# An attention layer with an adjacency: the layernorm statistics by other VectorE instructions, the maxima turned on VectorE instead of TensorE, the output projection ahead of the maxima

## The chip, the cores and the metric

The kernel runs on one core of a Trainium2 chip. The metric is the device time of one execution in microseconds (us), the median of a few; lower is better. The engines of a core run side by side and meet at semaphores: TensorE (PE) does matmuls into PSUM and loads weights for them (PEld), VectorE (DVE), ScalarE (ACT) and GpSimd (POOL) work element by element, and SyncE (SP) issues the DMAs. TensorE, VectorE and ScalarE reach PSUM; GpSimd works on SBUF alone.

## What is computed

Attention of 8 heads over 8 batches of 2048 nodes with 256 features, its scores raised by the logarithm of a dense adjacency, then an output projection with bias, a residual and a layernorm, all in float32:

```python
q = split_heads(x @ Wq.T); k = split_heads(x @ Wk.T); v = split_heads(x @ Wv.T)   # 8 heads of 32
scores = einsum('bhqd,bhkd->bhqk', q, k) / sqrt(32) + log(adj + 1e-6)[:, None]
out = einsum('bhqk,bhkd->bhqd', softmax(scores), v)
y = out.reshape(b, n, 256) @ Wo.T + bo
x = layernorm(x + y)            # over the features, eps 1e-5
```

The kernel multiplies exp(score - maximum) by adj + 1e-6 instead of adding the logarithm; the sum for the softmax comes from a column of ones beside the values.

## The kernel before

First a projection phase: 32 chunks of 512 rows of x are loaded, transposed on TensorE, split into two float16 halves and multiplied with the weights. SyncE stores the halves of q and k and the values v to DRAM, double buffered (`x_in`, `hi_st`, `lo_st`, `v_st`, all in the memory that `adjT` takes later). GpSimd has nothing to do in this phase.

Then the attention: 8 batches, each 4 chunks of 512 queries (`c`), each in 2 passes (`j`, with 4 heads, `g` is 0 or 1), each of 16 blocks (`u`), so 32 blocks a chunk and 1024 in all. The order of the work is written out by hand, engine by engine, and everything waits by semaphore counts. In block `i` TensorE does

- four score tiles of block i + 2 (line 591, `("s", i + 2, x)`), each 128 keys x 512 queries, into a ring of three PSUM banks. ScalarE takes the exponential of each: tiles 0 to 2 into SBUF (line 718), tile 3 in place (line 713);
- one maxima group (12 matmuls, line 575): raw scores of the next pass into four banks that only this group uses, which VectorE reduces to maxima (line 819). The group waits for the reduction of the group before it;
- the products with the values (line 654), which wait for the weights of the block.

The weights are the exponentials times the transposed adjacency. GpSimd does tiles 0 to 2 (lines 934 and 938), VectorE tile 3 (line 804, `weights_a`, from PSUM), and by that frees the bank. VectorE also turns the adjacency of the next chunk in 32x32 blocks (line 813, `turn_adj`), in blocks with even `u`; SyncE loads it and ScalarE adds 1e-6.

Around that stand, once or twice a chunk:

- the maxima of the next pass (`max_t`, in block 11). A last reduction gives 16 columns (line 823), TensorE transposes them (line 601) into a bank of the ring, VectorE writes a high and a low float16 half (lines 841 and 844) into `mrow`, and two DMAs (`place_maxima`, line 352) put them as two more rows under the queries;
- the output projection of the chunk before (line 607, four tiles in blocks 12 to 15 of the first pass), each tile in a bank of the ring. VectorE adds it to `y`, which holds x plus the bias (line 851), and takes the statistics (line 853). Behind the last tile seven instructions on 128x4 elements combine them (lines 858 to 868);
- GpSimd's inverse root and product for the layernorm (lines 959 and 961) in block 1 of the second pass, ScalarE's normalization in blocks 2 to 5, and the store; then x is loaded into `y` again, and GpSimd adds the bias in block 12 of the second pass (line 950). GpSimd also scales the attention by its denominators in block 7 of each pass (line 946).

A ring item waits until the item three places ahead of it in the ring has been consumed (`consumed`): tiles 0 to 2 by the exponential, tile 3 by the weights product of VectorE, a projection by the addition to `y`.

## Time and profile before

| | |
|---|---|
| median of 3 runs | 4335.52 us (4331.62 to 4350.2) |
| the profiled execution | 4346.71 us, its span 4344.9 us |
| TensorE busy, matmuls | 4105.4 us, 94% |
| VectorE busy | 3686.3 us, 85% |
| ScalarE busy | 2704.9 us, 62% |
| GpSimd busy | 3842.9 us, 88% |
| granted TensorE clock, mean | 0.975 of full speed |
| chain of work that ended last | PE 54%, POOL 25%, issue 12%, DVE 5% |

The span is the time from the first to the last instruction; the execution is 1.8 us longer. Busy shares are averages over phases with different limits: the projections end near 300 us, a prologue with the first maxima reaches to 370 us, the attention fills the rest. Matmuls are pipelined and their ends are modelled, so periods between starts tell more than busy times.

### The profile page before, as it was taken

How to read it: one execution, taken by the hardware profiler on the slowest of the kernel's cores; microseconds unless marked ns; L12 is line 12 of the kernel's file. 1: busy time of each engine (PE TensorE's matmuls, PEld its weight loads, DVE VectorE, ACT ScalarE, POOL GpSimd, SP SyncE). 2: the span in 40 equal slices, each digit the busy share in tenths (PEclk: the TensorE clock that was granted, in tenths of full speed). 3: DMA queues.
4: the chain of work that ended last, by engine and by line, in shares of the span. 5: the costliest groups of instructions: out<-in, count | busy, mean ns of one | idle time of the engine just before them, and what ended most of it. 6: DMA issues, size and time to landing. Idle time of an engine off the chain costs nothing.

```text
span 4344.9 us, 98318 instructions
## 1 busy us (share of the span) xinstructions
PE 4105.4 (94%) x31056; PEld 1351.9 (31%) x31056; DVE 3686.3 (85%) x3587; ACT 2704.9 (62%) x4805; POOL 3842.9 (88%) x2217
## 2 busy tenths in 40 slices
PE   8987999999999999999999999999999999999996
PEld 5642223222222232222232322222322322222322
DVE  5658898888888888888888898888988888889882
ACT  3324666666666666666666666666666666666664
POOL 1005999999999999999999999999999999999997
PEclk9987999999999999999999999999999999999998
DMA  6785333543345333443336333543346333453310
GB/s 212 239 244 88 62 66 75 102 81 66 60 90 101 70 66 75 93 91 59 63 82 115 67 66 71 98 90 57 60 86 109 72 61 69 99 86 66 61 42 24
DMA packets 1442777, 378.57 MB, mean 87 GB/s; under 512 B 1275216, under 2 KB 1415632, under 8 KB 1442256
## 3 DMA queue, kind: packets, MB, share of 16 engines
q1 hardware_dynamic: 1442256, 372.09, 41.6%
q8 instruction: 269, 4.41, 0.4%
q14 instruction: 252, 2.06, 0.2%
HBM read 286.39 MB, written 67.63 MB: 81 GB/s over the span
## 4 chain that ended last, share of the span: by engine, by line
PE 54%; POOL 25%; issue 12%; DVE 5%; ACT 2%; SPq 1%; DMA 1%; POOLq 0%; ACTq 0%; DVEq 0%
PE ps L654 22%; POOL pw L934 15%; PE ps L591 13%; PE ps L575 10%; POOL pw L938 8%; PE ps L533 5%; DVE mpart L819 3%; PE ps L607 3%; ACT pw L718 1%; POOL attnT L946 1%; DVE adjT L813 1%; DVE pw L804 1%; PE ps L524 1%; ACT ps L713 1%; SPq L346 0%
## 5 line engine op out<-in xcount | busy, mean ns | idle before, releaser
L934 POOL TENSOR_TENSOR pw<-pw,adjT 128x1024 f32<-128x1024 f32 x1024 | 2436.4, 2379 | 427.9 <-ACT pw L718 426.5
L819 DVE TENSOR_REDUCE mpart<-ps 128x4 f32<-128x2048 f32 x1024 | 2341.8, 2287 | 342.1 <-PE ps L575 338.0
L718 ACT ACTIVATE pw<-ps 128x512 f32<-128x512 f32 x3072 | 1711.3, 596 | 1260.8 <-PE ps L591 1253.9
L654 PE MATMUL ps<-pw,vmain 128*33 128x512 f32 x8192 | 1981.0, 602 | 29.9 <-POOL pw L934 23.4
L938 POOL TENSOR_TENSOR pw<-pw,adjT 128x512 f32<-128x512 f32 x1024 | 1322.8, 1292 | 45.5 <-ACT pw L718 45.5
L591 PE MATMUL ps<-qst,kmain 98*64 98x512 f16 x8192 | 1298.1, 391 | 36.0 <-issue 19.4
L575 PE MATMUL ps<-knat,qnat 32*128 32x512 f16 x12288 | 868.3, 386 | 115.5 <-DVE mpart L819 113.9
L591 PEld LDWEIGHTS ps<-qst,kmain 98*64 98x64 f16 x8192 | 398.0, 109 | 1209.6 <-issue 760.6
L804 DVE TENSOR_TENSOR pw<-ps,adjT 128x512 f32<-128x512 f32 x1024 | 698.7, 682 | 68.3 <-ACT ps L713 54.6
L654 PEld LDWEIGHTS ps<-pw,vmain 128*33 128x33 f32 x8192 | 456.6, 112 | 928.4 <-issue 446.0
L713 ACT ACTIVATE ps<-ps 128x512 f32<-128x512 f32 x1024 | 606.8, 593 | 98.2 <-PE ps L591 98.2
L575 PEld LDWEIGHTS ps<-knat,qnat 32*128 32x128 f16 x12288 | 230.2, 93 | 628.4 <-DVE mpart L819 452.4
L813 DVE STREAM_TRANSPOSE adjT<-adj_nat 128x512 f32<-128x512 f32 x512 | 353.8, 691 | 29.1 <-POOL pw L934 14.7
L706 ACT ACTIVATE adj_nat<-adj_nat 128x1024 f32<-128x1024 f32 x256 | 267.0, 1043 | 53.7 <-DMA adj_nat<-in_adj 38.1
L533 PE MATMUL ps<-adjT 128*128 128x512 f16 (+1 forms) x1536 | 256.8, 327 | 1.5 <-DVE adjT L773 1.5
L690 ACT ACTIVATE adjT<-ps 128x512 f16<-128x512 f32 x128 | 76.4, 597 | 170.2 <-PE ps L533 170.2
L533 PEld LDWEIGHTS ps<-adjT 128*128 128x128 f16 x1536 | 150.7, 98 | 95.6 <-issue 4.4
L783 DVE SCALAR_TENSOR_TENSOR adjT<-ps,adjT 128x512 f16<-128x512 f32 x128 | 88.6, 692 | 83.6 <-ACT adjT L690 83.6
L607 PE MATMUL ps<-woT,attnT 128*128 128x256 f32 x512 | 146.4, 410 | 11.3 <-POOL attnT L946 10.2
L607 PEld LDWEIGHTS ps<-woT,attnT 128*128 128x128 f32 x512 | 88.7, 192 | 49.7 <-ACT pw L718 24.9
L946 POOL TENSOR_TENSOR attnT<-attnT,rden 128x512 f32<-128x512 f32 x64 | 82.6, 1290 | 11.3 <-DMA rden<-rscr 11.3
L750 ACT ACTIVATE pvd_s<-ps 97x512 f32<-97x512 f32 x128 | 76.2, 595 | 23.7 <-PE ps L654 23.3
(39 smaller groups left out, 713.3 us busy)
## 6 DMA issues: line engine op xcount, KB each, us to landing
adj_nat<-in_adj SPq DMA_DIRECT2D x2048, 64.0 KB, 2.4
qk_parts<-adjT SPq DMA_DIRECT2D x128, 256.0 KB, 2.6
qst<-qk_parts SPq DMA_DIRECT2D x192, 128.0 KB, 2.9
kmain<-qk_parts SPq DMA_DIRECT2D x48, 512.0 KB, 9.1
adjT<-in_x SPq DMA_DIRECT2D x32, 512.0 KB, 4.4
v_rows<-adjT SPq DMA_DIRECT2D x32, 512.0 KB, 3.2
knat<-qk_parts SPq DMA_DIRECT2D x32, 512.0 KB, 3.7
qnat<-qk_parts SPq DMA_DIRECT2D x128, 128.0 KB, 2.7
```

The source lines that it names most:

```text
L533: mm = nc.tensor.matmul(out, left[l][k], right[r][k], start=(i == 0 and k == 0), stop=(i == len(pairs) - 1 and k == DT - 1))
L575: mm = nc.tensor.matmul(banks[:, h, :], qnat[rows, k % 2, l, t * P:(t + 1) * P], knat[rows, g, r, kc * 512:(kc + 1) * 512], start=(i == 0) ...
L591: mm = nc.tensor.matmul(bank[half * 64:half * 64 + 64, :], kmain[:, g, h, keys], qst[:, j % 2, h, :], start=True, stop=True)
L607: mm = nc.tensor.matmul(bank[:, 0:D], attnT[:, k % 2, g, t * P:(t + 1) * P], woT[:, g, :], start=(g == 0), stop=(g == HG - 1))
L654: mm = nc.tensor.matmul(pvd[h * 64:h * 64 + VW, :], vmain[:, g, 2 * w + x // 2, 2 * s + h, :], pw[:, i % RB, x, :], start=(w == 0 and x < ...
L713: nc.scalar.activation(bank, bank, ACT.Exp, scale=SCALE).then_inc(exp_a, 1)
L718: nc.scalar.activation(pw[:, i % RB, x, :], bank, ACT.Exp, scale=SCALE).then_inc(exp_b, 1)
L804: nc.vector.tensor_tensor(pw[:, i % RB, 3, :], bank, adjT[:, c % 2, 2 * w + 1, :], ALU.mult).then_inc(mul_a, 1)
L813: nc.vector.transpose(adjT[:, cc % 2, kt, :], adj_nat[:, kt // 2 % 2, kt % 2, :]).then_inc(adjt_cp, 1)
L819: nc.vector.tensor_reduce(mpart[:, k % 2, :, t, kc], banks, AX_X, ALU.max).then_inc(max_red, 1)
L934: nc.gpsimd.tensor_tensor(slot[:, 0:2], slot[:, 0:2], adjT[:, c % 2, 2 * w, :].unsqueeze(1).to_broadcast([P, 2, QC]), ALU.mult).then_inc(m ...
L938: nc.gpsimd.tensor_tensor(slot[:, 2], slot[:, 2], adjT[:, c % 2, 2 * w + 1, :], ALU.mult).then_inc(mul_b, 1)
```

## The change

The work is the same; the changes are where it is done and in which order.

- Maxima: TensorE's transpose and its ring item go. ScalarE writes the negated high half in float16 (`split_maxima`) and back in float32; VectorE reduces the two columns to the low half, and turns both halves in 32x32 blocks (`turn_maxima`), behind the weights product of block 11. Four DMAs of 32 partitions place them.
- Statistics: each projection tile gets a `bn_aggr` (mean and variance) instead of the seven instructions behind the fourth; GpSimd adds eps and negates the mean in two more instructions.
- Bias: GpSimd adds it to x in the projection phase, SyncE stores the sum to DRAM (`xb_rows`), and the residual load reads that. The next x load into the buffer waits for the addition.
- Order: TensorE does the projection tile ahead of the maxima group; VectorE the addition and the statistics ahead of the reduction, and the turn of adj behind the reduction.

```diff
 def block_items(i, first, last):
-    return (tiles[:2] + max_t + [("max",)] + tiles[2:3] + extra_items(j, u, first, last) + tiles[3:] + [("pvd",)])
+    return tiles[:2] + extra_items(j, u, first, last) + [("max",)] + tiles[2:] + [("pvd",)]
...
+                    sp.wait_ge(xb_done, n + 1)
+                    sp.dma_start(xb_rows[chunk_rows(n), :].rearrange("(t p) d -> p t d", p=P), xb_st[:, s]
+                                 ).then_inc(xb_stored[s], 16)
...
             def place_maxima(b, j):
                 sp.wait_ge(maxt_cp, NPASS * b + j + 1)
-                for r in range(2):
-                    sp.dma_start(qst[KROWS + r:KROWS + r + 1, j % 2], mrow[:, r, :]
-                                 ).then_inc(mrow_in[j % 2], 16)
+                for i in range(4):
+                    sp.dma_start(qst[KROWS:SROWS, j % 2].rearrange("r h (t q) -> r (h t) q", t=QT)[:, :, i * 32:(i + 1) * 32],
+                                 mrow[i * 32:(i + 1) * 32, :]).then_inc(mrow_in[j % 2], 16)
...
+            def split_maxima(b, k):
+                J = NPASS * b + k
+                act.wait_ge(m_ready, J + 1)
...
+                nc.scalar.activation(mparts[:, 0, :], m16[:, :, 0], ACT.Copy, scale=-1.0).then_inc(mhi, 1)
+                act.wait_ge(mhi, J + 1)
+                nc.scalar.activation(m16[:, :, 1], mparts[:, 0, :], ACT.Copy).then_inc(mhi_back, 1)
...
+            def turn_maxima(b, k):
+                J = NPASS * b + k
+                dve.wait_ge(mhi_back, J + 1)
+                with nc.allow_low_precision(reason="the low half of a value, from two addends"):
+                    nc.vector.tensor_reduce(mparts[:, 1, :], m16[:, :, :], AX_X, ALU.add, negate=True).then_inc(mlo, 1)
+                dve.wait_ge(mlo, J + 1)
...
+                nc.vector.transpose(mrow[:, :], mparts[:, :, :].rearrange("p r n -> p (r n)")).then_inc(maxt_cp, 1)
...
                     unit = max_unit(j, u, last)
-                    if has_max_t(j, u, last):
-                        item = ("max_t", j + 1)
+                    extra = extra_items(j, u, first, last)
+                    for item in extra:
                         ring_out(item, ps[:, banks[item], :], b)
+                        dve.wait_ge(nmean_done, LEAD + NC * b + item[1])
+                        dve.wait_ge(st_done, QT * (NC * b + item[1]) + item[2] + 1)
+                    if unit:
+                        max_out(b, *unit, mx_ps)
                     kt = adj_turn(j, u, last)
                     if kt:
                         turn_adj(b, *kt)
-                    if unit:
-                        max_out(b, *unit, mx_ps)
                     if not (last and i + LB >= NBLK):
                         weights_a(b, i + LB, ps[:, banks[("s", i + LB, 3)], :])
-                    for item in extra_items(j, u, first, last):
-                        ring_out(item, ps[:, banks[item], :], b)
+                    for item in extra:
+                        aggregate(b, *item[1:])
+                    if has_max_t(j, u, last):
+                        turn_maxima(b, j + 1)
...
+            def add_bias(b, last):
+                for c in range(NC):
...
+                    nc.gpsimd.tensor_tensor(xb_st[:, s], x_in[:, s],
+                                            bo_b[:, :].unsqueeze(1).to_broadcast([P, QT, D]), ALU.add
+                                            ).then_inc(xb_done, 1)
...
-                nc.gpsimd.tensor_tensor(rstd[:, :], mv[:, 6, :], minus_half[:, :], ALU.pow).then_inc(rstd_done, 1)
+                nc.gpsimd.tensor_tensor(rstd[:, :], mv[:, :, 1], ln_eps[:, :], ALU.add)
+                nc.gpsimd.tensor_tensor(nmean[:, :], mv[:, :, 0], minus_one[:, :], ALU.mult).then_inc(veps_done, 1)
+                pool.wait_ge(veps_done, C + 1)
+                nc.gpsimd.tensor_tensor(rstd[:, :], rstd[:, :], minus_half[:, :], ALU.pow).then_inc(rstd_done, 1)
                 pool.wait_ge(rstd_done, C + 1)
```

VectorE, blocks 12 to 15 of a first pass, before (819 is the reduction of a maxima group, 804 the weights product, 813 a turn of adj, 851 and 853 a projection tile's addition and statistics, 831 the reciprocal of the denominators):

```order
L831 RECIPROCAL rout<-rin 128x8
L813 STREAM_TRANSPOSE adjT<-adj_nat 128x512
L819 TENSOR_REDUCE mpart<-ps 128x4
L804 TENSOR_TENSOR pw<-ps,adjT 128x512
L851 TENSOR_TENSOR y<-ps,y 128x256
L853 BN_STATS stats<-y 128x6
L819 TENSOR_REDUCE mpart<-ps 128x4
L804 TENSOR_TENSOR pw<-ps,adjT 128x512
L851 TENSOR_TENSOR y<-ps,y 128x256
```

The same place after the change (836 is the reduction, 821 the weights product, 830 the turn, 869, 871 and 874 addition, statistics and aggregate, 847 and 851 the maxima's low half and turn):

```order
L847 TENSOR_REDUCE mparts<-m 128x16
L851 STREAM_TRANSPOSE mrow<-mparts 128x32
L858 RECIPROCAL rout<-rin 128x8
L869 TENSOR_TENSOR y<-ps,y 128x256
L871 BN_STATS stats<-y 128x6
L836 TENSOR_REDUCE mpart<-ps 128x4
L830 STREAM_TRANSPOSE adjT<-adj_nat 128x512
L821 TENSOR_TENSOR pw<-ps,adjT 128x512
L874 BN_AGGR mv<-stats 128x2
L869 TENSOR_TENSOR y<-ps,y 128x256
```

The addition and the statistics have moved from behind the weights product to ahead of the reduction, and the turn from ahead of the reduction to between it and the weights product.

TensorE in blocks 11 and 12 of a first pass, before (591 score tiles, 575 the maxima group, 654 values, 601 the transpose of the maxima, 607 a projection tile):

```order
L591 MATMUL ps<-qst,kmain 64x512 x4
L601 MATMUL ps<-ident,m 16x128
L575 MATMUL ps<-knat,qnat 128x512 x12
L591 MATMUL ps<-qst,kmain 64x512 x4
L654 MATMUL ps<-pw,vmain 33x512 x4
L591 MATMUL ps<-qst,kmain 64x512 x4
L575 MATMUL ps<-knat,qnat 128x512 x12
L591 MATMUL ps<-qst,kmain 64x512 x2
L607 MATMUL ps<-woT,attnT 128x256 x2
L591 MATMUL ps<-qst,kmain 64x512 x2
```

And after (597, 581, 657 and 610 are the same in the changed kernel):

```order
L597 MATMUL ps<-qst,kmain 64x512 x4
L581 MATMUL ps<-knat,qnat 128x512 x12
L597 MATMUL ps<-qst,kmain 64x512 x4
L657 MATMUL ps<-pw,vmain 33x512 x4
L597 MATMUL ps<-qst,kmain 64x512 x4
L610 MATMUL ps<-woT,attnT 128x256 x2
L581 MATMUL ps<-knat,qnat 128x512 x12
L597 MATMUL ps<-qst,kmain 64x512 x4
L657 MATMUL ps<-pw,vmain 33x512 x4
```

The transpose has gone, and the projection tile has moved from between the third and the fourth score tile to ahead of the maxima group. The item three places ahead of it in the ring is now the fourth score tile of the block before.

## Rows read from the trace of the kernel before

**Rows 1.** Time line, one block: start, us, engine, line, operation [idle before it <- releaser].

```profile
1680.10 0.83 PE L575 MATMUL ps<-knat,qnat 32*128 32x512 f16 x12
...
1680.98 2.29 DVE L819 TENSOR_REDUCE mpart<-ps 128x4 f32<-128x2048 f32 x1 [0.57 <-PE ps L575]
...
1681.31 1.89 PE L654 MATMUL ps<-pw,vmain 128*33 128x512 f32 x8
...
1683.18 0.68 DVE L804 TENSOR_TENSOR pw<-ps,adjT 128x512 f32<-128x512 f32 x1
...
1683.56 0.82 PE L575 MATMUL ps<-knat,qnat 32*128 32x512 f16 x12
...
1683.89 0.66 DVE L813 STREAM_TRANSPOSE adjT<-adj_nat 128x512 f32<-128x512 f32 x1
...
1684.32 0.17 PEld L591 LDWEIGHTS ps<-qst,kmain 98*64 98x64 f16 x4 [0.42 <-DVE pw L804]
```

**Rows 2.** Time line of GpSimd, two weights products one block apart.

```profile
1648.07 2.37 POOL L934 TENSOR_TENSOR pw<-pw,adjT 128x1024 f32<-128x1024 f32 x1
...
1651.61 2.37 POOL L934 TENSOR_TENSOR pw<-pw,adjT 128x1024 f32<-128x1024 f32 x1
```

**Rows 3.** Time line of GpSimd at the layernorm of two chunks that follow each other.

```profile
1550.19 1.27 POOL L938 TENSOR_TENSOR pw<-pw,adjT 128x512 f32<-128x512 f32 x1 [1.23 <-ACT pw L718]
1551.42 1.02 POOL L959 TENSOR_TENSOR rstd<-mv,minus_half 128x4 f32<-128x4 f32 x1
...
1674.58 1.02 POOL L959 TENSOR_TENSOR rstd<-mv,minus_half 128x4 f32<-128x4 f32 x1
```

**Rows 4.** Time line of blocks 15 and the next, with a projection tile.

```profile
1537.11 0.83 PE L575 MATMUL ps<-knat,qnat 32*128 32x512 f16 x12
...
1538.20 1.13 PE L607 MATMUL ps<-woT,attnT 128*128 128x256 f32 x4
...
1541.00 0.41 DVE L851 TENSOR_TENSOR y<-ps,y 128x256 f32<-128x256 f32 x1
...
1541.45 0.43 DVE L853 BATCH_NORM_STATS2 stats<-y 128x6 f32<-128x256 f32 x1
...
1541.81 0.83 PE L575 MATMUL ps<-knat,qnat 32*128 32x512 f16 x12
```

**Rows 5.** The last statistics instruction: durations in ns, min/median/max.

```profile
L868 DVE TENSOR_TENSOR mv<-mv x32: 161/2210/2248, 554.4 to 4337.9; 128x4 f32<-128x4 f32 x32
...
L868 DVE TENSOR_TENSOR mv<-mv 128x4 f32<-128x4 f32 x32 | 56.6, 1769 | 1.1
```

**Rows 6.** Time line of TensorE behind the statistics that follow [rows 4].

```profile
1548.32 0.83 PE L575 MATMUL ps<-knat,qnat 32*128 32x512 f16 x12 [2.98 <-DVE mpart L819]
...
1549.53 3.36 PE L654 MATMUL ps<-pw,vmain 128*33 128x512 f32 x8
...
1553.47 0.83 PE L575 MATMUL ps<-knat,qnat 32*128 32x512 f16 x12
```

**Rows 7.** Time line of TensorE, the maxima groups of blocks 10 and 11.

```profile
1581.18 0.83 PE L575 MATMUL ps<-knat,qnat 32*128 32x512 f16 x12
...
1585.60 0.83 PE L575 MATMUL ps<-knat,qnat 32*128 32x512 f16 x12
```

**Rows 8.** Time line of the last chunk with statistics beside attention.

```profile
4254.96 8.79 DVE L858 TENSOR_TENSOR mv<-stats 128x4 f32<-128x4 f32 x1
...
4266.46 1.27 POOL L938 TENSOR_TENSOR pw<-pw,adjT 128x512 f32<-128x512 f32 x1 [2.73 <-ACT pw L718]
```

**Rows 9.** SyncE: placing the maxima (issue in ns; landing), and eight adj loads.

```profile
L352 SPq DMA_DIRECT2D qst<-mrow x128: 519/576/1615, 367.2 to 4236.1; - x128
...
DMA to landing us min/median/max: 1.6/1.8/3.1
...
1676.03 4.05 SPq L346 DMA_DIRECT2D adj_nat<-in_adj  x8
```

**Rows 10.** Window 200 to 300 us: busy us by engine, clock, DMA share, GB/s.

```profile
200.00:300.00 100.00, 96.94 (x641) 61.92 (x638) 59.21 (x77) 36.23 (x64) 0.00 (x0) 1.00 0.84 251
```

More of the change, by code:

```diff
@@ L111, in block_items @@
     tiles = [] if last and i + LB >= NBLK else [("s", i + LB, x) for x in range(4)]
-    max_t = [("max_t", j + 1)] if has_max_t(j, u, last) else []
-    return (tiles[:2] + max_t + [("max",)] + tiles[2:3] + extra_items(j, u, first, last) + tiles[3:] + [("pvd",)])
+    return tiles[:2] + extra_items(j, u, first, last) + [("max",)] + tiles[2:] + [("pvd",)]
 def tail_items():
@@ L120, in prologue_ring_items @@
 def prologue_ring_items():
-    return [("max_t", 0)] + [("s", i, x) for i in range(LB) for x in range(4)]
+    return [("s", i, x) for i in range(LB) for x in range(4)]
 RING = 3
@@ L179, in attention_layer @@
         minus_half = sb("minus_half", [P, QT], F32)
+        minus_one = sb("minus_one", [P, QT], F32)
+        ln_eps = sb("ln_eps", [P, QT], F32)
         adjT = sb("adjT", [P, 2, KT, QC], F32)
@@ L297, in _ @@
         def _(sp):
-            for done in (*hi_stored, *lo_stored, *v_stored, out_done, *raw_in, *rscr_in, *rden_in):
+            for done in (*hi_stored, *lo_stored, *v_stored, *xb_stored, out_done, *raw_in, *rscr_in, *rden_in):
                 sp.sem_inc(done, LEAD)
@@ L505, in _ @@
         def _(pe):
-            for done in (v_ps, maxt_mm):
+            for done in (v_ps,):
                 pe.sem_inc(done, LEAD)
-            pe.wait_ge(const_ready, 2)
+            pe.wait_ge(const_ready, 4)
             pe.wait_ge(w_ready, 64)
@@ L598, in ring_item @@
                     score(b, k, item[2], bank)
-                elif kind == "max_t":
-                    pe.wait_ge(m_ready, NPASS * b + k + 1)
-                    nc.tensor.transpose(bank[0:4 * QT, 0:P], m16[:, :], ident[:, :]).then_inc(maxt_mm, 1)
                 else:
@@ L706, in add_eps @@
                 nc.scalar.activation(part, part, ACT.Copy, bias=ADJ_EPS).then_inc(eps_done, 1)
+            def split_maxima(b, k):
+                J = NPASS * b + k
+                act.wait_ge(m_ready, J + 1)
+                if not isinstance(b, int) or b > 0 or k > 0:
+                    act.wait_ge(maxt_cp, J)
+                nc.scalar.activation(mparts[:, 0, :], m16[:, :, 0], ACT.Copy, scale=-1.0).then_inc(mhi, 1)
+                act.wait_ge(mhi, J + 1)
+                nc.scalar.activation(m16[:, :, 1], mparts[:, 0, :], ACT.Copy).then_inc(mhi_back, 1)
             def exponent(item, bank, b):
@@ L836, in ring_out @@
                 C = NC * b + k
-                if kind == "max_t":
-                    dve.wait_ge(maxt_mm, LEAD + J + 1)
-                    if not isinstance(b, int) or b > 0 or k > 0:
-                        dve.wait_ge(mrow_in[(k - 1) % 2], 32 * (NPASS // 2 * b + (k - 1) // 2 + 1))
-                    nc.vector.tensor_scalar(mrow[:, 0, :], bank[0:4 * QT, 0:P], -1.0, None, ALU.mult
-                                            ).then_inc(mhi, 1)
-                    dve.wait_ge(mhi, J + 1)
-                    nc.vector.scalar_tensor_tensor(mrow[:, 1, :], bank[0:4 * QT, 0:P], -1.0, mrow[:, 0, :],
-                                                   ALU.mult, ALU.subtract).then_inc(maxt_cp, 1)
-                elif kind == "proj":
+                if kind == "proj":
                     t = item[2]
                     if t == 0:
-                        dve.wait_ge(xb_done, C + 1)
+                        dve.wait_ge(xres_in, 16 * (C + 1))
                     dve.wait_ge(proj_mm, QT * C + t + 1)
@@ L906, in attend_batch @@
                         ring_out(item, ps[:, banks[item], :], b)
+                        dve.wait_ge(nmean_done, LEAD + NC * b + item[1])
+                        dve.wait_ge(st_done, QT * (NC * b + item[1]) + item[2] + 1)
+                        aggregate(b, *item[1:])
             attention_batches(dve, attend_batch)
@@ L919, in _ @@
                                     base=0, pattern=[[-1, P]], channel_multiplier=1).then_inc(const_ready, 1)
-            pool.wait_ge(const_ready, 2)
+            pool.wait_ge(const_ready, 4)
             nc.gpsimd.memset(kmain[KROWS:SROWS], 1.0).then_inc(k_ones, 1)
@@ L977, in attend_batch @@
                         norm_scalars(b, c - 1)
-                    if g == 1 and u == 12:
-                        add_bias(b, c)
                 if last:
```

73 lines of the change are left out of this document (34 added, 39 removed).

## The prediction

> **What bounds the kernel now.** I read the page's first lines, then the time line of single stretches; shares alone mislead here. By the page TensorE is 94% busy, GpSimd 88% (though it has nothing to do until the attention starts), VectorE 85%. The span of 4344.9 us has some 300 us of projections, 70 us of prologue and 1024 attention blocks (32 chunks of queries, 32 blocks each). The rows show three paces of a block:
> - TensorE alone: from one maxima group to the next 3.46 us [rows 1], made of maxima 0.76, scores 0.45, values 1.72, scores 0.53. It waits for nothing there.
> - GpSimd alone: 3.54 us from one weights product to the next [rows 2].
> - VectorE: the reduction starts 0.88 us behind the maxima group's start, the weights product (0.68 us) 2.20 us behind that, and a turn of adj takes 0.66 us, of which 0.61 count, since an instruction starts 0.05 to 0.09 us before the one ahead ends [rows 1]; 3.1 us a block on average.
>
> A chunk takes 1674.58 - 1551.42 = 123.16 us [rows 3], 12.4 us over 32 x 3.46 = 110.7. I account for it by places:
> - output projection: in its four blocks the period is 4.70 us [rows 4], so 4 x 1.24 = 5.0 us;
> - the layernorm statistics: the last of their VectorE instructions, 128x4 elements, takes 161 ns at best and 2210 ns at the median, until a GpSimd product ends [rows 5]. The next maxima group comes 6.51 us behind the one before, and the one behind it 5.15 us [rows 6]: 3.05 us of waiting and 1.69 us in which the values' matmuls run slowly (8 in 3.36 us [rows 6] against 1.89 us [rows 1]). 4.74 us;
> - the transpose of the maxima: 4.42 us instead of 3.46 [rows 7], 0.96 us, twice a chunk: 1.9 us;
> - the remaining 0.8 us is GpSimd's pace, where TensorE has caught up with it.
>
> GpSimd waits 1.23 us behind the same stall, and does its two layernorm steps (1.02 and 0.2 us) while it would wait anyway [rows 3]. So a chunk is a TensorE path with VectorE delays in it. GpSimd is close behind: a 512-column product takes it 1550.19 to 1551.42, 1.23 us [rows 3], a 1024-column one the other 2.31 of its 3.54, so 32 x 3.54 + 2 x 1.23 for the attention's scaling + 2.3 for the bias + 1.2 = 119.3 us.
>
> **What the change removes.** (a) The statistics stall. The mean of the last instruction is 1769 ns [rows 5], so (1769 - 161) / 2050 = 78% of 32, 25 chunks, pay it: 25 x 4.74 = -118 us. (b) The transposes on TensorE with the two VectorE copies: 63 x 0.96 = -60 us. (c) In the last chunk a statistics instruction took 8.79 us [rows 8]; there are no maxima left there and GpSimd sets the pace. It idled 2.73 us behind that [rows 8] and has a bias of 2.3 us: -5 us. (d) The bias in the other 31 chunks relieves GpSimd alone: it takes away the 0.8 us of its pace, -25 us, and no more, since TensorE is the longer path.
>
> The Trainium skill ("SBUF — State Buffer", "SBUF: two separate sides") says that a VectorE instruction with two SBUF inputs and a GpSimd one exclude each other for a whole instruction. The 2210 ns agree; the 8.79 us instruction sat through four GpSimd products, more than the rule tells. By that rule the two-SBUF removal is all gain and the forecast would be about 118 us faster; what speaks against it is the order of the rest, which the page doesn't speak of.
>
> **What it moves, and what that costs.** Three score banks rotate. The third score tile of a block, and now the output projection, need the bank of the previous block's fourth tile, which the weights product on VectorE frees.
> - (e) The turn of adj now stands between the reduction and the weights product in every second block. The product's start goes from 0.88 + 2.20 = 3.08 us behind the maxima group's start to 3.69, its end to 4.37, and TensorE sees it some 0.06 us later: 4.43. TensorE wants the bank at 3.46 + 0.76 = 4.22 [rows 1]. So it waits 0.21 us where it waited for nothing. 14 such blocks a chunk lie outside the projection: 14 x 0.21 x 31 = +91 us. Bounds: 0 (if 0.2 us of slack exists that I don't see) and the whole turn, 0.61 us (+265 us).
> - (f) The output projection stands ahead of the maxima group. It waits for the previous weights product; VectorE's add and statistics (0.41 and 0.43 us [rows 4]) wait for it and stand ahead of the reduction; and the reduction ahead of the next weights product. That is a ring: projection 1.18, add 0.45, statistics and their wait 0.51, reduction 2.20, product 0.68, signal 0.06 = 5.08 us, and 5.71 with a turn. Three periods (turn, none, turn) are 16.50, the last block to the next maxima group 4.52, the first wait 0.1: 21.1 us for what takes 4 x 3.46 = 13.85. Excess 7.3 us against 5.0 now: 2.3 x 31 = +71 us. Bounds: 0, if the projection found a free bank, and +150, if the add starts a further half a microsecond late. TensorE idles 1.2 us in a turn's block here.
> - (g) The maxima's split: ScalarE waits for the reduced maxima (3.48 us behind the group of block 10) ahead of its exponentials, then does two small activations. The trace has none so small on ScalarE; the nearest is 0.16 us for 4 columns on VectorE [rows 5], the far end 0.68 us for 512 columns [rows 1]. I take 0.17, near the small one. They finish near 3.9 us, the exponentials would start at 3.4, and a score tile waits about 0.25 us. At the same place the last reduction to 16 columns (some 0.2 us, by the same row) and the turn delay the product to 4.68, a wait of 0.53, 0.32 more than in (e), which covers the other. 62 x 0.32 = +20 us; bounds 0 and, with 0.68 us for an activation, 62 x 1.3 = +80.
> - (h) VectorE's new low half and 32x32 transposes stand behind the weights product of block 11: two instructions between 0.15 and 0.7 us each, in time in which it waits for the next group (0.57 us) or the projection; 0, at most 0.5 us a pass, +31. Four aggregates a chunk replace seven small instructions, hidden behind the same wait. GpSimd gets two more instructions of 0.2 us: 0, since it does them where it idles.
> - (i) Placing the maxima takes four DMAs instead of two: at 576 ns an issue and 1.8 us to landing. They go out behind eight adj loads (4.05 us [rows 9]), which now wait for the later turn: last landing 11.8 us behind the group of block 10, TensorE needs it at 14.2. Cost 0, with 2.4 us to spare.
> - (j) Projections: GpSimd is idle there, 2.38 us of bias in 8.7 us, and the x load two chunks on goes out after it. The 16.8 MB more of stores, and 0.52 MB a chunk, go onto engines 84% busy at 251 GB/s [rows 10]; 251 + 60 = 311 GB/s against 251 / 0.84 = 299. The last 100 us stretch by up to 4 us; the drained stores at the end add some 2. I take +5.5; bounds +1 and +25 (if all 32 chunks stretch from 8.7 to 9.4).
>
> The Trainium skill ("SBUF — State Buffer", "A bandwidth-pool intuition that's wrong") gives HBM about 358 GB/s per core. By that (j) would be 2 us; it changes nothing else.
>
> **Sum.** -118 - 60 - 5 - 25 + 91 + 71 + 20 + 5.5 = -20.5 us. The profiled execution took 4346.7 us, so 4326; it is 11 us over the median of the runs shown (4335.5), and I carry the difference over: 4315. GpSimd's need falls to 117.4 us a chunk against TensorE's 122.4, so it should no longer set a pace: what is late next is the VectorE weights product.
>
> **Rivals.**
> 1. The waits of (e) to (g) don't surface. For it: GpSimd's pace leaves TensorE 0.08 us a block; against it: TensorE runs back to back at 3.46. Then GpSimd's 117.4 us and the 3.4 us it idles at the projection bound a chunk: 120.8 against 123.2, 2.4 x 32 = -77, with (c) and (j) about -77 us: 4259.
> 2. Slower: the clock. In the ring of (f) TensorE idles 1.2 us in a turn's block. Behind the 3 us stall the values' matmuls went from 1.89 to 3.36 us [rows 6], and the granted clock of the whole is 0.975. If 1.2 us of idling is enough to bring it to the lower level, each chunk loses one to three times 1.69 us, 52 to 157 us: +105 - 20 = +85, about 4420. It decides where idling in the ring exceeds what the clock stands; 0.66 us (the transposes) did not lower it, 2.98 did.
> 3. Slower: the maxima land late. If the four placements, in pieces of 64 bytes, take over 2.4 us longer than I think, TensorE waits for them in up to 62 passes; at 1 us each +62 - 20 = +42, about 4377.
> 4. The change doesn't do what it says: the product pw<-ps,adjT reads one PSUM and one SBUF operand and stays; if it were it that collides, nothing of (a) would go: -20 + 118, 4433. It takes 0.68 us while GpSimd works on beside it [rows 1, 2], so I give that 0.02.
>
> **How the numbers follow.** Forecast 0.55 (own range 4280 to 4357), rival 1 0.17, rival 2 0.14, rival 3 0.12, rival 4 0.02. What a measurement can tell from no change is 0.5%, 22 us: 4314 to 4357. Of the forecast's 0.55, 0.27 lies below 4314 and 0.27 within, 0.01 above; with rival 1 faster is 0.44, same 0.27, and slower, with rivals 2 to 4, 0.29. Range: 4235 (rival 1 with a little more) to 4405 (rival 3 and the lower half of rival 2).
>
> **What would show it.** No VectorE instruction on 4 columns over 0.3 us; no gap of 6.5 us between maxima groups. Periods alternating 3.67 and 3.46 us, with TensorE's weight load waiting for the weights product; projection periods 5.7, 5.1, 5.7; GpSimd waiting some tenths in most blocks. It is wrong if even blocks stay at 3.46, or projection blocks at 4.7, or if the projections end over 10 us later.

## The result, and the profile after

The changed kernel takes 4308.22 us (median of 5, 4305.09 to 4311.54); the kernel before, on the same chip, 4335.52 us (5 runs, 4331.62 to 4350.2). The ratio is 0.9932, 95% interval 0.9913 to 0.9951: 27 us faster. The forecast was 4315 us and "faster" had the largest chance, so it was right. Along TensorE's path the terms of its sum held; what a part of the change is worth by itself is something else than its term, and that is what the experiments are about.

The profiled execution of the kernel before (4346.71 us) was 11 us slower than its median, the one of the changed kernel (4308.57 us) was at its median. So differences between the two traces (38.4 us of span) hold 11 us that the medians don't show.

The page after: busy time by engine, the chain that ended last, and two groups of instructions (busy us and mean ns of one; idle before, and what ended it).

```profile
PE 4037.1 (94%) x30992; PEld 1370.5 (32%) x30992; DVE 3590.5 (83%) x3491; ACT 2708.8 (63%) x4933; POOL 3852.4 (89%) x2283
...
PE 43%; DVE 24%; ACT 15%; issue 14%; SPq 2%; POOL 1%; DMA 1%; DVEq 1%; ACTq 1%; POOLq 0%
...
L821 DVE TENSOR_TENSOR pw<-ps,adjT 128x512 f32<-128x512 f32 x1024 | 682.5, 667 | 54.7 <-ACT ps L727 54.7
...
L968 POOL TENSOR_TENSOR pw<-adjT,bo_b 128x1024 f32<-128x1024 f32 x32 | 75.2, 2351 | 201.6 <-DMA xb_rows<-pw 196.5
```

The busy shares hardly differ from before (TensorE 94%, VectorE 85%, GpSimd 88%), by 2 points at most. What differs is the chain: GpSimd falls from 25% of it to 1%, VectorE rises from 5% to 24% and ScalarE from 2% to 15%. The kernel has changed what it waits for, and the span only from 4344.9 to 4306.5 us.

The new small instructions (same columns):

```profile
L874 DVE BATCH_NORM_AGGREGATE mv<-stats 128x2 f32<-128x6 f32 x128 | 21.5, 168 | 0.8 <-DVE stats L871 0.5
...
L977 POOL TENSOR_TENSOR rstd<-mv,ln_eps 128x4 f32<-128x4 f32 x32 | 6.4, 200 | 8.0 <-DVE mv L874 8.0
L718 ACT ACTIVATE mparts<-m 128x16 f16<-128x16 f32 x64 | 13.8, 216 | 74.1 <-DVE m L839 74.1
```

No VectorE instruction takes 2 us on four columns any more [rows 5]. ScalarE's split waits 74.1 / 64 = 1.2 us each time for the reduced maxima, and its exponentials stand behind it and wait as well.

The waits (what waited, for what: us in total, times, longest), and below them the row of the kernel before that answers the first:

```profile
PEld ps L597 <- DVE pw L821: 308.2, 487, 1.2
...
PEld ps L610 <- DVE pw L821: 135.6, 99, 1.7
...
PE ps L597 <- DVE pw L821: 25.0, 64, 0.7
...
PE ps L597 <- DMA qst<-mrow: 1.9, 2, 1.1
```

```profile
PEld ps L591 <- DVE pw L804: 303.5, 684, 7.4
```

TensorE's weight load waits for VectorE's weights product 487 times at a score tile. That by itself is no sign of the change: before, it waited 684 times and as long in all. The weight load comes ahead of its matmul, so only a part of such a wait delays the matmul. What is new are the 99 waits at a projection tile, and the 64 of the score matmuls themselves. The small delay behind each turn of adj shows in the periods below and not in these rows. For the placed maxima TensorE waits twice.

The time line of TensorE after, with VectorE's rows in the projection's ring. First the start of a batch, then two blocks of the projection, two normal periods, and the period with the maxima's split:

```profile
1348.57 0.62 PE L597 MATMUL ps<-qst,kmain 98*64 98x512 f16 x4 [2.38 <-issue]
...
1515.16 0.83 PE L581 MATMUL ps<-knat,qnat 32*128 32x512 f16 x12
...
1518.55 0.70 DVE L830 STREAM_TRANSPOSE adjT<-adj_nat 128x512 f32<-128x512 f32 x1
1519.17 0.65 DVE L821 TENSOR_TENSOR pw<-ps,adjT 128x512 f32<-128x512 f32 x1
...
1519.88 1.13 PE L610 MATMUL ps<-woT,attnT 128*128 128x256 f32 x4 [1.19 <-DVE pw L821]
...
1520.94 0.83 PE L581 MATMUL ps<-knat,qnat 32*128 32x512 f16 x12
1521.05 0.42 DVE L869 TENSOR_TENSOR y<-ps,y 128x256 f32<-128x256 f32 x1 [1.14 <-PE ps L610]
1521.51 0.43 DVE L871 BATCH_NORM_STATS2 stats<-y 128x6 f32<-128x256 f32 x1
...
1522.13 2.29 DVE L836 TENSOR_REDUCE mpart<-ps 128x4 f32<-128x2048 f32 x1 [0.19 <-DVE stats L871]
1522.15 1.89 PE L657 MATMUL ps<-pw,vmain 128*33 128x512 f32 x8
...
1525.07 1.13 PE L610 MATMUL ps<-woT,attnT 128*128 128x256 f32 x4 [0.60 <-DVE pw L821]
...
1538.92 0.83 PE L581 MATMUL ps<-knat,qnat 32*128 32x512 f16 x12
...
1542.59 0.82 PE L581 MATMUL ps<-knat,qnat 32*128 32x512 f16 x12
...
1546.05 0.83 PE L581 MATMUL ps<-knat,qnat 32*128 32x512 f16 x12
...
1574.55 0.83 PE L581 MATMUL ps<-knat,qnat 32*128 32x512 f16 x12
...
1575.77 0.62 PE L597 MATMUL ps<-qst,kmain 98*64 98x512 f16 x4 [0.39 <-DVE pw L821]
...
1578.47 0.83 PE L581 MATMUL ps<-knat,qnat 32*128 32x512 f16 x12
```

The reader is to see four things. Away from the projection and the split, the periods between maxima groups alternate between 3.67 us (1538.92 to 1542.59, behind a turn of adj) and 3.46 us. The ring of the projection goes round in 5.19 us without a turn (projection to projection, 1519.88 to 1525.07), where 5.08 was forecast, and in 5.78 with one (maxima group to maxima group, 1515.16 to 1520.94), where 5.71 was forecast: each instruction of VectorE waits for the one ahead, and the product at its end releases the next projection. The period in which a score tile waits for the product of block 10, behind the last reduction of the maxima and the split, takes 3.92 us (1574.55 to 1578.47); before, the period with the transpose took 4.42 [rows 7]. And TensorE's idle 1.19 us in the ring did not slow its values' matmuls: eight in 1.89 us, as in a normal block [rows 1], where behind the 3 us stall they took 3.36 [rows 6].

Three stretches (busy us of PE, PEld, DVE, ACT, POOL; granted clock, DMA share, GB/s):

```profile
100.00:200.00 100.00, 100.00 (x655) 65.37 (x653) 60.07 (x82) 38.91 (x69) 28.21 (x12) 1.00 0.95 302
200.00:300.00 100.00, 96.20 (x642) 61.06 (x639) 58.78 (x77) 36.23 (x64) 23.51 (x10) 1.00 0.96 293
1200.00:4000.00 2800.00, 2663.62 (x20812) 848.80 (x20810) 2440.84 (x2331) 1850.82 (x3376) 2683.53 (x1599) 1.00 0.42 80
```

The DMA engines are 96% busy between 200 and 300 us, against 84% [rows 10].

Over 2800 us of attention the mean of the granted clock rounds to 1.00, the upper level of 2.4 GHz; before, it was 0.99 there. Behind the 3 us stall of [rows 6] it had fallen (first line, kernel before). In the ring it stays up (second line, changed kernel):

```profile
1549.50:1552.90 3.40, 3.40 (x12) 0.84 (x10) 3.20 (x3) 1.09 (x2) 2.45 (x3) 0.54 0.08 24
```

```profile
1519.00:1530.00 11.00, 9.19 (x64) 3.44 (x64) 8.28 (x12) 4.36 (x10) 10.04 (x6) 1.00 0.05 14
```

It still falls for a few us in the changed kernel, at four of the five batch changes inside the loop over batches (1 to 2, up to 5 to 6), where TensorE idles 1.9 to 2.4 us. One of them, with the 12 matmuls of a maxima group at 1.47 us instead of 0.83:

```profile
1838.06 0.67 PE L597 MATMUL ps<-qst,kmain 98*64 98x512 f16 x4 [2.12 <-issue]
```

```profile
1838.00:1842.00 4.00, 3.94 (x24) 1.25 (x26) 1.82 (x1) 2.17 (x4) 3.74 (x3) 0.57 0.33 53
```

At the fifth, 1348.57 in the time line above, it stayed at 1.00 behind an idle time of 2.38 us.

Where the 38.4 us of span came from, by the starts of GpSimd's layernorm step, one a chunk: the first one is 3.2 us later than before (566.35 against 563.12), the 29 chunks behind it take 3550.9 instead of 3581.4 us (-30.5), the next one -5.7, and what follows to the end -5.5.

### The profile page after: what moved, and what is told of

The parts are those of the page before. It is cut to its first block, busy times and chain, and to the rows that moved or that the text cites. A ratio compares the mean times of both kernels' runs of the same rounds, so it can differ in the third digit from the quotient of the medians.

```text
span 4306.5 us, 98629 instructions
## 1 busy us (share of the span) xinstructions
PE 4037.1 (94%) x30992; PEld 1370.5 (32%) x30992; DVE 3590.5 (83%) x3491; ACT 2708.8 (63%) x4933; POOL 3852.4 (89%) x2283
## 4 chain that ended last, share of the span: by engine, by line
PE 43%; DVE 24%; ACT 15%; issue 14%; SPq 2%; POOL 1%; DMA 1%; DVEq 1%; ACTq 1%; POOLq 0%
PE ps L657 15%; PE ps L597 12%; DVE mpart L836 8%; DVE adjT L830 7%; PE ps L581 7%; DVE pw L821 7%; ACT ps L727 6%; ACT pw L732 6%; PE ps L539 5%; PE ps L610 3%; ACT adj_nat L710 3%; SPq L348 1%; POOL pw L948 1%; PE ps L530 1%; DVE stats L871 0%
## 5 line engine op out<-in xcount | busy, mean ns | idle before, releaser
L657 PE MATMUL ps<-pw,vmain 128*33 128x512 f32 x8192 | 1938.1, 594 | 3.5 <-POOL pw L948 2.5
L597 PE MATMUL ps<-qst,kmain 98*64 98x512 f16 x8192 | 1256.5, 386 | 102.8 <-DVE pw L821 25.0
L952 POOL TENSOR_TENSOR pw<-pw,adjT 128x512 f32<-128x512 f32 x1024 | 1303.7, 1273 | 31.9 <-ACT pw L732 31.7
L581 PE MATMUL ps<-knat,qnat 32*128 32x512 f16 x12288 | 859.2, 382 | 42.7 <-DVE mpart L836 41.1
L657 PEld LDWEIGHTS ps<-pw,vmain 128*33 128x33 f32 x8192 | 465.9, 111 | 839.7 <-issue 588.6
L821 DVE TENSOR_TENSOR pw<-ps,adjT 128x512 f32<-128x512 f32 x1024 | 682.5, 667 | 54.7 <-ACT ps L727 54.7
L968 POOL TENSOR_TENSOR pw<-adjT,bo_b 128x1024 f32<-128x1024 f32 x32 | 75.2, 2351 | 201.6 <-DMA xb_rows<-pw 196.5
L869 DVE TENSOR_TENSOR y<-ps,y 128x256 f32<-128x256 f32 x128 | 54.3, 424 | 135.4 <-PE ps L610 135.4
```

Of the source, the lines that this page charges most:

```text
L581: mm = nc.tensor.matmul(banks[:, h, :], qnat[rows, k % 2, l, t * P:(t + 1) * P], knat[rows, g, r, kc * 512:(kc + 1) * 512], start=(i == 0) ...
L597: mm = nc.tensor.matmul(bank[half * 64:half * 64 + 64, :], kmain[:, g, h, keys], qst[:, j % 2, h, :], start=True, stop=True)
L657: mm = nc.tensor.matmul(pvd[h * 64:h * 64 + VW, :], vmain[:, g, 2 * w + x // 2, 2 * s + h, :], pw[:, i % RB, x, :], start=(w == 0 and x < ...
L821: nc.vector.tensor_tensor(pw[:, i % RB, 3, :], bank, adjT[:, c % 2, 2 * w + 1, :], ALU.mult).then_inc(mul_a, 1)
L952: nc.gpsimd.tensor_tensor(slot[:, 2], slot[:, 2], adjT[:, c % 2, 2 * w + 1, :], ALU.mult).then_inc(mul_b, 1)
```

## The experiments

Each was timed beside the kernel before, on one chip; the ratio is to that. The sets ran on different chips, and the kernel before took 4334.65 to 4340.70 us in them (medians), 4335.52 us beside the changed kernel; so a difference between runs of two sets is good to some 5 us.

### Taking the orders back one at a time

`turn_first` puts the turn of adj ahead of the reduction again (and so ahead of the projection's addition):

```diff
+                    kt = adj_turn(j, u, last)
+                    if kt:
+                        turn_adj(b, *kt)
                     for item in extra:
...
-                    kt = adj_turn(j, u, last)
-                    if kt:
-                        turn_adj(b, *kt)
```

> The changed kernel with the turn of adj first in its block on VectorE, ahead of projection and reduction, everything else as changed. My theory, that the turn behind the reduction makes TensorE wait for the weights product: the periods between maxima groups no longer alternate 3.66 and 3.46 us, the projection periods of 5.79 become about 5.2, and TensorE's path of a chunk falls by 12 x 0.20 + 2 x 0.2 + 2 x 0.6 = 4.0 us, from 121.8 to 117.8, where GpSimd's 117.8 us of work and its waits take over: a chunk of about 119.5 us, 70 us less than the changed kernel, about 4235 us (4190 to 4260). Rival, that the turn's place costs nothing because something else sets 3.66: within 10 us of the changed kernel's 4308.

4244.18 us, ratio 0.9778 (0.9765 to 0.9791), as expected within 10 us: the turn's place costs 64 us while the projection's ring is there (67 by the ratios). The ring has only its shorter period now:

```profile
1505.25 1.13 PE L610 MATMUL ps<-woT,attnT 128*128 128x256 f32 x4 [0.60 <-DVE pw L821]
...
1510.44 1.13 PE L610 MATMUL ps<-woT,attnT 128*128 128x256 f32 x4 [0.60 <-DVE pw L821]
```

`proj_old` puts the projection tile back between the third and the fourth score tile, and the addition and statistics behind the weights product (TensorE's line of it; VectorE's lines are moved to match):

```diff
-    return tiles[:2] + extra_items(j, u, first, last) + [("max",)] + tiles[2:] + [("pvd",)]
+    return tiles[:2] + [("max",)] + tiles[2:3] + extra_items(j, u, first, last) + tiles[3:] + [("pvd",)]
```

> The changed kernel with the output projection back behind the third score tile on TensorE and its addition and statistics back behind the weights product on VectorE (the aggregate of a tile follows one block later); the turn stays behind the reduction. My theory, a ring of projection, addition, statistics, reduction, weights product: the four projection periods fall from 5.15, 5.78, 5.19, 5.79 to 4.7 to 4.9, 2.7 us less a chunk, 31 x 2.7 = 84 us of TensorE's path; with what GpSimd takes back, 60 to 84 us less: about 4235 us. The alternation of 3.66 and 3.46 stays. Rival, that GpSimd sets the pace of a chunk anyway: no change, 4300 to 4315.

4252.27 us, ratio 0.9799 (0.9786 to 0.9813): the ring costs 56 us, a little less than the 60 to 84 expected.

`both_old` has both edits:

> The changed kernel with both orders back as they were before: the turn ahead of the reduction, the projection behind the third score tile. TensorE's path is then 110.8 + 5.0 + 0.5 = 116.3 us a chunk, below GpSimd's 117.8, which sets the pace (3.54 us a block in most blocks): a chunk of 118 to 119 us, 31 x 3.3 = 100 us less than the changed kernel, about 4205 us. Under the rival, that the change's gain is all there is and the orders are neutral: 4308.

4200.33 us, ratio 0.9680 (0.9665 to 0.9695); once more, later:

> both_old once more beside the two above, on the same chip, since their differences are a few tenths of a per cent: 4200 us, within 8.

4202.51 us, ratio 0.9685 (0.9668 to 0.9703). So the two orders cost 108 us together. Everything else in the change, ScalarE's split included, is worth 140 us. GpSimd's time line in this kernel:

```profile
1510.57 2.35 POOL L951 TENSOR_TENSOR pw<-pw,adjT 128x1024 f32<-128x1024 f32 x1 [0.65 <-ACT pw L732]
...
1514.11 2.36 POOL L951 TENSOR_TENSOR pw<-pw,adjT 128x1024 f32<-128x1024 f32 x1
```

It idles 0.65 us once a chunk and otherwise goes from product to product every 3.54 us. A chunk takes 118.25 us, about the sum of 32 x 3.54, 2.5 for the two scalings, 1.6 for the layernorm and 0.65 of idling. GpSimd is the bound here.

### The statistics alone, and with it the bias

`before_aggr` is the kernel before with the aggregates (one behind the weights product of the next block) and GpSimd's two added steps, nothing else:

```diff
-                        nc.vector.tensor_tensor(mv[:, 0, :], stats[:, :, 1], stats[:, :, 4], ALU.subtract)
...
-                        nc.vector.tensor_tensor(mv[:, 6, :], mv[:, 3, :], mv[:, 5, :], ALU.add).then_inc(var_done, 1)
+            def aggregate(b, c, t):
+                nc.vector.bn_aggr(mv[:, t, :], stats[:, t, :]).then_inc(var_done, 1)
```

> The kernel before with one edit: the seven statistics instructions on 128x4 elements replaced by bn_aggr per tile and two more small GpSimd instructions. My theory, that the two-SBUF instructions cost 4.74 us in 25 chunks, of them 1.69 by the slow clock: the 6.5 and 5.15 us periods behind the projection go to 4.7 and 3.46, TensorE's path of a chunk falls to 118.4 us, but GpSimd still has its bias and needs 119.8 with its extra instructions, so a chunk comes to about 120 us: 3.2 x 31 + 8 = 105 us less than before, about 4230 us (4210 to 4260). Rival, that GpSimd, which idled only 3.4 us a chunk, keeps the end where it is: less than 20 us.

4272.45 us, ratio 0.9841 (0.9827 to 0.9854): -68 us, where 105 were expected. The mechanism holds, the size not:

```profile
1522.83 2.35 POOL L937 TENSOR_TENSOR pw<-pw,adjT 128x1024 f32<-128x1024 f32 x1 [0.40 <-ACT pw L720]
...
1529.93 0.20 POOL L962 TENSOR_TENSOR rstd<-mv,ln_eps 128x4 f32<-128x4 f32 x1
...
1650.35 0.20 POOL L962 TENSOR_TENSOR rstd<-mv,ln_eps 128x4 f32<-128x4 f32 x1
```

The chunk is 120.42 us, and GpSimd idles 0.40 us in it. As soon as the stall is gone, GpSimd's pace (with the bias, 2.35 us) takes over. A chunk away from the batch changes took 123.14 us before (mean of 19), so it gains 2.7 us and not the 3.2 expected; the expectation had also counted the gain for all 31 chunks, see below.

`old_maxima` is `both_old` with the maxima done as before: transposed on TensorE, split on VectorE, placed by two DMAs.

```diff
+    max_t = [("max_t", j + 1)] if has_max_t(j, u, last) else []
+    return tiles[:2] + max_t + [("max",)] + tiles[2:3]
...
+                    nc.tensor.transpose(bank[0:4 * QT, 0:P], m16[:, :], ident[:, :]).then_inc(maxt_mm, 1)
```

> both_old (both orders as before, 4200 us) with the maxima turned on TensorE as in the kernel before: the transpose in the ring, two VectorE copies, two DMAs. It tests what the turn on VectorE is worth. GpSimd's pace holds a chunk at 118.25 us in both_old with TensorE's path at 116.3; the transposes add 2 x 0.96 less the 2 x 0.26 of the new way: 117.7. My theory: little shows, 0.3 to 1.2 us a chunk, +10 to +35 us, 4210 to 4235 us. Rival, that the 60 us of my prediction are a gain wherever it stands: +45 us, 4245 us.

4199.97 us, ratio 0.9681 (0.9664 to 0.9697): the same as `both_old`, against an expectation of 10 to 35 us slower. Where GpSimd is the bound, the transposes of TensorE lie beside its work and taking them away brings nothing. This kernel and `before_aggr` differ only in the bias, so moving that is worth 4272 - 4200 = 72 us here (69 by the ratios), 2.3 us x 31, which is its whole duration.

`both_old_act` is `both_old` with GpSimd's two added steps on ScalarE:

```diff
-                nc.gpsimd.tensor_tensor(rstd[:, :], mv[:, :, 1], ln_eps[:, :], ALU.add)
-                nc.gpsimd.tensor_tensor(nmean[:, :], mv[:, :, 0], minus_one[:, :], ALU.mult).then_inc(veps_done, 1)
+                nc.scalar.activation(rstd[:, :], mv[:, :, 1], ACT.Copy, bias=LN_EPS)
+                nc.scalar.activation(nmean[:, :], mv[:, :, 0], ACT.Copy, scale=-1.0).then_inc(veps_done, 1)
```

> both_old with the two small GpSimd steps of the layernorm (adding eps, negating the mean) on ScalarE, which is 63% busy. GpSimd sets the pace of both_old, so each 0.2 us taken from it comes off the end: 32 x 0.45 = 14 us, about 4186 us (4178 to 4198). Rival, that ScalarE's wait for the aggregates makes its exponentials late: no gain or slower, 4200 to 4215.

4186.79 us, ratio 0.9649 (0.9633 to 0.9665), as expected: 15.7 us less than `both_old_again` beside it, so 0.4 us of GpSimd a chunk, 32 times, come out whole. It is the fastest version here, 3.5% faster than the kernel before.

### The orders alone, in the kernel before

`before_turn_late` moves only the turn behind the reduction:

```diff
+                    if unit:
+                        max_out(b, *unit, mx_ps)
                     kt = adj_turn(j, u, last)
...
-                    if unit:
-                        max_out(b, *unit, mx_ps)
```

> The kernel before with one edit: the turn of adj stands behind the reduction on VectorE. It tests the one cost by itself, away from the rest of the change. My theory: periods after a block with a turn become 3.66 us, about 14 x 0.2 + 2 x 0.6 in the chunk less the 0.8 us in which GpSimd set the pace: +2.0 to +3.3 us a chunk, +60 to +100 us, about 4415 us. Rival, that the wait only shows in the changed kernel, since here TensorE catches up with GpSimd: under 20 us.

4327.60 us (10 runs), ratio 0.9988 (0.9978 to 0.9997): no cost at all, where 60 to 100 us were expected. The time line behind the projection:

```profile
1538.20 0.16 DVE L868 TENSOR_TENSOR mv<-mv 128x4 f32<-128x4 f32 x1
1538.30 2.29 DVE L819 TENSOR_REDUCE mpart<-ps 128x4 f32<-128x2048 f32 x1
...
1538.59 2.35 POOL L934 TENSOR_TENSOR pw<-pw,adjT 128x1024 f32<-128x1024 f32 x1 [1.60 <-ACT pw L718]
```

And the last statistics instruction in all chunks (ns, min/median/max):

```profile
L868 DVE TENSOR_TENSOR mv<-mv x32: 161/164/165, 556.6 to 4318.9; 128x4 f32<-128x4 f32 x32
```

The periods did become 3.66 and 3.46 us, as forecast. But TensorE comes to the projection later, so GpSimd runs out of work there and idles 1.60 us, just while VectorE's two-operand instructions run. They take 0.16 us, and the stall of 4.74 us is gone. The turn cost what was said, and paid it back at the statistics.

`before_proj_early` moves only the projection, the addition and the statistics:

```diff
-    return (tiles[:2] + max_t + [("max",)] + tiles[2:3] + extra_items(j, u, first, last) + tiles[3:] + [("pvd",)])
+    return (tiles[:2] + max_t + extra_items(j, u, first, last) + [("max",)] + tiles[2:] + [("pvd",)])
```

> The kernel before with one edit: the projection tile ahead of the maxima group on TensorE, its addition and statistics (with the seven small instructions behind the fourth) ahead of the reduction on VectorE. My theory, the ring: four periods of 4.70 us become 5.1 to 5.2, and about 5.2 with a turn, since the turn stands ahead of the reduction but can't start ahead of the addition only where that waits: +2 us a chunk; the statistics' stall remains. +45 to +85 us, about 4400 us. Rival, that the moved tile hides the statistics' stall, since the reduction waits less: under 20 us or faster.

4392.41 us, ratio 1.0141 (1.0124 to 1.0158), as expected: +58 us. The turn is still ahead of the reduction, and the ring goes round in 5.50 us with a turn and 4.90 without (three starts of maxima groups):

```profile
1534.68 0.83 PE L575 MATMUL ps<-knat,qnat 32*128 32x512 f16 x12
...
1540.18 0.83 PE L575 MATMUL ps<-knat,qnat 32*128 32x512 f16 x12
...
1545.08 0.83 PE L575 MATMUL ps<-knat,qnat 32*128 32x512 f16 x12
```

### The suspected instruction by itself

`after_pair` is the changed kernel with one more VectorE instruction a chunk, whose result nothing uses; it has two SBUF operands of 4 columns. `after_single` has one with a single SBUF operand at the same place.

```diff
+                    if j % HG == 1 and u == 5:
+                        nc.vector.tensor_tensor(spare[:, :], minus_half[:, :], minus_one[:, :], ALU.add)
```

```diff
+                    if j % HG == 1 and u == 5:
+                        nc.vector.tensor_reduce(spare[:, 0:1], minus_half[:, :], AX_X, ALU.add)
```

> The changed kernel with one VectorE tensor_tensor more per chunk, 128x4 from two SBUF tensors into a spare one, behind the weights product of block 5 of the second pass, while GpSimd works back to back. Its result is not used. Theory of exclusion: it takes 0.16 to 2.3 us (mean 1 to 1.5), until a GpSimd product ends, and the next reduction is late by that less the 0.6 us that VectorE would wait: 32 x 0.4 to 1.0 = +13 to +35 us. Rival, that the 2.2 us were the cost of instructions on so few columns or of their waits: 0.16 us each and no change.

> The control for after_pair: the same place, a tensor_reduce of one SBUF tensor of 128x4 instead of the tensor_tensor of two; its result is not used either. Theory of exclusion: 0.16 to 0.2 us each, no wait, within 5 us of the changed kernel (4308). Rival, that any VectorE instruction in that place is held up: as after_pair.

`after_pair` takes 4334.05 us (10 runs), `after_single` 4309.85, both beside 4334.65 of the kernel before (ratios 0.9996, interval 0.9986 to 1.0005, and 0.9946, 0.993 to 0.9963). One instruction on four columns gives back nearly all that the change brought: 24 us, 0.76 a chunk. Its durations, then those of the single one:

```profile
L910 DVE TENSOR_TENSOR spare<-minus_half,minus_one x32: 965/1664/7881, 459.3 to 4278.1; 128x4 f32<-128x4 f32 x32
```

```profile
L910 DVE TENSOR_REDUCE spare<-minus_half x32: 145/147/148, 458.6 to 4249.0; 128x1 f32<-128x4 f32 x32
```

One chunk of `after_pair`:

```profile
1571.59 2.37 POOL L951 TENSOR_TENSOR pw<-pw,adjT 128x1024 f32<-128x1024 f32 x1
...
1572.31 1.66 DVE L910 TENSOR_TENSOR spare<-minus_half,minus_one 128x4 f32<-128x4 f32 x1
...
1573.90 2.28 DVE L837 TENSOR_REDUCE mpart<-ps 128x4 f32<-128x2048 f32 x1
```

The instruction ends (1573.97) when GpSimd's product does (1573.96), though GpSimd's next product follows at once (at 1573.90). The Trainium skill ("SBUF — State Buffer", "SBUF: two separate sides") says that the two exclude each other for a whole instruction, and these rows agree; that one of the 32 waited 7.88 us, more than two of GpSimd's rounds of 3.54 us, goes beyond it. The control is another operation as well as one with a single operand. But a product of two tensors with one of them in PSUM isn't held up either: the weights product takes 0.67 us beside the same GpSimd work.

## Why the prediction was right, and where its sum was not

The forecast of the changed kernel's chunk held: 122.4 us on average were forecast and 122.4 measured (3550.9 / 29; away from the batch changes 121.8). TensorE's path, with VectorE's weights product in it, is the longer one in both kernels, and along one path the terms add up: the 19 chunks away from the batch changes went from 123.14 to 121.76 us, -1.4 each, where the terms give -1.56 (4.74 + 1.9 + 0.8 less 2.3, 2.94 and 0.64).

The same terms are wrong as prices of the parts. The experiments divide the change in two; (g), ScalarE's split, stays in `both_old`. All but the two orders: -118 - 60 - 5 - 25 + 20 + 5.5 = -182.5 us forecast, -140 measured. The two orders: +91 + 71 = +162 forecast, +108 measured. They are off by 43 and 54 us in opposite directions. Without the orders GpSimd sets the pace (118.3 us a chunk in `both_old`) and cuts the gain. With them TensorE's path is 121.8 us, GpSimd has room, and the whole of both shows. The terms sum up only because the change keeps both kernels on the same side of GpSimd's pace.

- **(a), the statistics, -118 us: the mechanism right, its worth alone not.** Alone it is worth 68 us. The prediction had GpSimd at 119.3 us a chunk, 3.9 below the 123.2 of the chunk, so a cost on TensorE's path could not be gained in full while the rest stayed as it was; `before_aggr` stops at 120.4. That bound was in the text, but only the rival used it. The count was off as well: seven chunks have no slow last instruction [rows 5], and the prediction took them for 4.74 us cheaper. Five of them stand behind a change of batch, and they are longer, not shorter: 124.5 to 128.5 us between GpSimd's layernorm steps. TensorE idles 2.4 to 5.0 us at the first score tile of a batch there, arrives late at the projection, and GpSimd idles when the statistics come, as in `before_turn_late`. In the time line of before, one such batch change and the projection behind it:

```profile
1358.25 0.71 PE L591 MATMUL ps<-qst,kmain 98*64 98x512 f16 x4 [4.95 <-issue]
...
1418.11 2.35 POOL L934 TENSOR_TENSOR pw<-pw,adjT 128x1024 f32<-128x1024 f32 x1 [1.12 <-ACT pw L718]
...
1423.09 2.36 POOL L934 TENSOR_TENSOR pw<-pw,adjT 128x1024 f32<-128x1024 f32 x1 [1.40 <-ACT pw L718]
```

  A stall reaches from one chunk into the next, so take the chunk of a batch change and the one behind it as a pair. By the terms each of the five pairs would get 1.6 us longer, as one of its two chunks has no stall to lose; they came out 0.8 shorter, 12 us in all. That is most of the 18 us between the sum (-20.5) and the span (-38.4), but it isn't shown to come from the change: two traces of one and the same kernel, `both_old` and `both_old_again`, differ by 8.8 us in these five chunks, and the trace of before was an execution 11 us above its median. Against the medians the sum is 7 us off (-20.5 to -27.3), and part of that is luck, as misses of up to 12 us stand behind it. The rest between the traces is the tail (-5.5, in no term) and (j), 2.4 us less than forecast. In the tail, from the last layernorm step but one to the end, 3.9 us are the bias: 72.5 us in `before_aggr`, 68.6 in `old_maxima`, 74.3 before and 68.8 after.
- **(b), the transposes, -60 us.** In the changed kernel the period at the maxima fell by 0.5 us, from 4.42 to 3.92: the 0.96 went, and the waits of (e) and (g), 0.21 and 0.25, came in their place. Where GpSimd is the bound the two ways are equal (`old_maxima`).
- **(c), the last chunk:** -5 forecast, -5.7 measured.
- **(d), the bias, -25 us.** It was priced by what GpSimd cost in the kernel before. With the stall gone and the orders as before it is worth 72 us.
- **(e), the turn, +91 us.** 0.21 us in every second block, measured 3.67 - 3.46 = 0.21; 12 blocks rather than 14 after those of the maxima. That is 78 us of TensorE's path over 31 chunks. Its price is 64 us with the ring and 52 without, as the kernels without it (`turn_first`, `both_old`) are held back by GpSimd's pace, and nothing in the kernel before, where it comes back at the statistics.
- **(f), the ring, +71 us.** 5.19 and 5.78 us a period instead of 5.08 and 5.71: in the rows above VectorE waits 0.19 us for its own statistics before the reduction. Excess 7.7 us a chunk (7.3 forecast); price 56 us with the turn late, 44 without.
- **(g), the split, +20 us.** Its period takes 3.92 us, 0.25 above that of a turn alone, 64 times: 16 us. The small activations take 0.22 us (0.17 taken). No run has it by itself.
- **(h)** GpSimd's two steps cost nothing in the changed kernel, as said: it idles about 4 us a chunk in the ring. In `both_old` they cost 16 us.
- **(i)** The placed maxima are waited for twice, 1.9 us in all (in `both_old` twice as well, 3.7 us at the longest).
- **(j), the projections, +5.5 us.** +3.1, and not by a stretch: TensorE's last matmuls of the projections start at 283.3 us, before at 284.9. The delay is in the stores at the end, for which the prediction had some 2 us. ScalarE's first work on the adjacency waits for them, for the last store of x plus bias in the changed kernel, for the values before:

```profile
309.10 2.00 ACT L706 ACTIVATE adj_nat<-adj_nat 128x1024 f32<-128x1024 f32 x2 [15.62 <-DMA v_rows<-adjT]
```

```profile
312.23 2.00 ACT L710 ACTIVATE adj_nat<-adj_nat 128x1024 f32<-128x1024 f32 x2 [20.32 <-DMA xb_rows<-pw]
```

  The rates were 302 and 293 GB/s with the DMA engines 95 and 96% busy, near the 299 worked out from the rows; the 358 GB/s that the Trainium skill gives ("SBUF — State Buffer", "A bandwidth-pool intuition that's wrong") were not reached.

The rivals: (1) is out, the waits surface. (2) is out for idling of 1.2 us, the clock stayed at 1.00 in the ring; it fell at batch changes, which no rival named. (3) happened twice in the whole run. (4) is out: the weights product still takes 0.67 us and the chunk got shorter.

In short: alone, the rest of the change is worth 140 us with GpSimd's pace as the floor, and the orders cost 108 on top of that floor, where 182 and 162 were forecast. Both differences have one root: costs of engines that are within 4 us a chunk of each other add up only as long as the same engine stays the bound.

## What to carry to other kernels

Before a stall on one engine is counted as gained, take the need of the next engine per period and cut the gain there: the prediction had that number (119.3) and left it to a rival. Costs of lateness on two engines don't add: a late TensorE gives GpSimd idle time, and what used to collide with GpSimd then passes free. When a change brings a removal and a new order together, time the removal with the old order: here the order gave back three quarters of the gain.

## What the runs showed of the hardware that was not expected

- A VectorE instruction with two SBUF operands on four columns waited, in 31 of 32 cases of `after_pair`, until the GpSimd product running at its start ended (1.66 us at the median). The one other waited through four more, 7.88 us, as one instruction did in the kernel before (8.79 us [rows 8]) and one in `before_turn_late` (8.82 us). GpSimd goes on without a gap in the short cases too, so what makes the long ones is open. With one SBUF operand it took 147 ns at the same place, and the aggregates 168 ns.
- TensorE idling 1.2 us every 11 us, and 0.6 us between, left the granted clock at 1.00, with eight values' matmuls in 1.89 us directly behind. The 3 us stall of the kernel before was followed by a clock of 0.54 and 3.36 us for the eight [rows 6]. Between them the length of the idle time alone did not decide: 2.38 us left it at 1.00, 2.12 us was followed by 0.57, both at the first score tile of a batch in the changed kernel.
